# A graph network on one core: dense share of three layers cut from eight column passes to seven, count tiles from 16 to 13 places

## Chip, cores and metric

The kernel runs on one core of a Trainium2 chip. The metric is the device time of one execution in microseconds (us), as the median of several executions; lower is better. All times below are us unless marked ns.

## What is computed

The input is a graph of N = 6250 nodes with 256 features each and E = 100000 edges, sorted by destination. Four layers run one after another. Cut to what matters:

```python
# layer 0: one message per edge, from the source's row and the relation's row
m = clifford_linear(h[src] * rel[edge_type], msg_w, msg_b) * gate[edge_type]
m = m * (deg_src[src] * deg_dst[dst]) ** -0.5
x = layernorm(x + clifford_linear(h + segment_sum(m, dst), upd_w, upd_b))
# layers 1 to 3: mean of the neighbours' rows; the third is added to x and normalised
mean = segment_sum(h[src], dst) / max(deg, 1)
h = relu(mean @ Wl.T + bl + h @ Wr.T)      # no relu in layer 3
out = layernorm(x + h)
```

Layers 1 to 3 add up, for every destination, the rows of the same sources: the same sparse matrix of edge counts (source by destination) times a table of node rows.

## The kernel before, in words

Edges are cut into 782 **chunks** of 128 and chunks into 196 **groups** of 4. Nodes are cut into 49 **blocks** of 128. `one_round_layer(k)` (L1231 on) writes one layer as a static sequence of **slots** for every engine. The constants stand at the head: `PASSES, PASS_COLS, LAST_COLS = 8, 512, 256` and `CHUNK_W = 16`.

**Two ways to sum.** In layers 1 to 3 the destinations are divided at D0 = N - ((PASSES - 1) * 512 + 256). Below D0 the sum is sparse: for each of the first G0 groups, GpSimd gathers 4 x 128 rows of the table by indirect DMA (L1485, ring of 4 groups), ScalarE makes their high part (L1622), VectorE the low part (L1827) and a matrix of window places (L1738), and TensorE does 8 products of 256 columns (L2015, `sums`). Every third group the window is turned and added to the sum `agg` (L2028, L1785). From D0 on the sum is dense: a table of edge counts, made once in layer 0, is loaded tile by tile (L1538, 512 KB), widened by ScalarE (L1635), and multiplied with the node rows split in two parts by ScalarE (L1632) and VectorE (L1835). One dense **unit** is one block of sources against the 512 columns of one pass: 4 products (L2055). A pass is 49 units. The last pass has 256 columns. With PASSES = 8 that is D0 = 2410 and G0 = 78; the 392 units are laid over slots 1 to 68 by `unit_slot`, 8 of them before slot 0; slots 69 to 77 have a group each and no unit. A block of nodes whose sum is complete is finished on TensorE by 4 + 4 products (L2104, L2077), on VectorE (L1884 on) and stored by SyncE (L1519). `start` holds the slot in which each node block begins. In layer 3 node rows also pass a layer norm, use 5 work tiles, and block j starts 10 slots after block j - 5 at the earliest.

**Layer 0** has a slot for each of the 196 groups. In a slot TensorE does three sets of 8 relation products (L1992, `relation`), 8 products that sum the messages of the group before (L2008, `sums`), and the products that count edges (L2041, `count_product`). GpSimd issues 4 gathers of node rows (L1485) and one of relation rows (L1491). VectorE multiplies (L1757).

**Counting.** Each of the last ND = NCH - 4 * G0 chunks (470 with G0 = 78) is counted once: VectorE writes one-hot matrices `lo_hot` (L1795, 128 places) and `key_hot` (L1796, KEYS = 13 * CHUNK_W * 4 = 832 places: 13 tiles of source blocks, CHUNK_W destinations counted from the chunk's first, 4 source blocks); TensorE multiplies them in two products of 448 and 384 columns into banks 2 and 3; ScalarE copies both banks to bf16 (L1656, `stage_count`); VectorE adds the 832 columns into a ring (L1815, `count_add`), from which SyncE stores 64 finished columns at a time (L1547). `count_product(i)` waits until ScalarE has copied count i - 1 out of the banks. Counts have two places in a slot, an even and an odd position. Between them on TensorE's queue lie `relation(s, 1)` and `relation(s, 2)`; on ScalarE's queue the copies of the odd position come first in the next slot, then `type_offs` (three instructions, L1599), then the copies of the even position.

```python
quad = [i for i in range(ND if first else 0) if i * NG // ND == position // 2]
return quad[-1:] if position % 2 else quad[:-1]
```

So a slot has 2 or 3 counts: with three, two of them stand directly behind each other at the even position. With ND = 470, 78 slots have three counts and 118 have two.

A chunk whose destinations span more than CHUNK_W places would send the whole program down another, many-round path (the branch at L2166); this is tested on the chip from the data.

Of the kernel before, what the change touches and what calls it, by code (L numbers as in the profile page):

```python
# [53 lines left out]
SEG_RING = 1024  # L54
ACT_HOTS = 3
POOL_REL = ((0,),)
PASSES, PASS_COLS, LAST_COLS = 8, 512, 256
COUNT_RING, STORE_COLS = 256, 64
ROW_PAIRS = 2
HALF, HALVES = 2, 3  # L60
RING0, RING = 4, 4
CHUNK_W = 16
HTILE = 4
AHEAD = 4
ATILES = 2
# [9 lines left out]
def ceil_div(a, b):  # L75
    return (a + b - 1) // b


def gnn_program(nc, x, src, dst, typ, rel, msg_w, msg_b, upd_w, upd_b, gate_w, gate_b,
# [13 lines left out]
    NG = ceil_div(NCH, GC)  # L93
# [17 lines left out]
    ND = NCH - C0  # L111
    NDP = NG * GC - C0
    TPW = ceil_div(NB, HTILE)
    HPW = ceil_div(NB, HALF)
    KEY_W = CHUNK_W * HTILE
    KEYS = TPW * KEY_W
# [13 lines left out]
    def chunk_dst_below(c):  # L130

        return int(SLOPE / GC * c + SLACK) + 2 + CHUNK_W

# [14 lines left out]
    with ExitStack() as ctx:  # L148
# [3 lines left out]
        def sb(name, shape, dt=F32, scope=None):  # L152
            return (scope or ctx).enter_context(nc.sbuf_tensor(name, shape, dt))
# [32 lines left out]
        def lent_seg(name, rows=P):  # L186
            at = row_w["block_rows"] + sum(w for n, w in list(seg_w.items())[:list(seg_w).index(name)])
            return rows_arena[0:rows, at:at + seg_w[name]]
# [158 lines left out]
        with nc.Block() as block:  # L347
# [160 lines left out]
            def _(dve):  # L508
# [39 lines left out]
                def violations():  # L548
# [3 lines left out]
                    for rows, c0, c1 in real:  # L552
                        if c1 > c0:
# [6 lines left out]
                            dve.tensor_scalar(chunk_out[0:rows, 1, c0:c1], chunk_pos[0:rows, 1, c0:c1],  # L560
                                              float(HTILE * (CHUNK_W - 1)), None, ALU.is_gt)
                    dve.tensor_scalar(chunk_row[:, 0, 0:ND], hi4[0:1, 0, 0:ND], 0.0, None, ALU.is_lt)
# [668 lines left out]
        def one_round_layer(k):  # L1231
# [7 lines left out]
            first, final = k == 0, k == 3  # L1239
# [61 lines left out]

            def counts_at(position):

                quad = [i for i in range(ND if first else 0) if i * NG // ND == position // 2]
                return quad[-1:] if position % 2 else quad[:-1]

            halves = ((0, HT0), (HT0, TPW))

            def chunks_for_store(k):

                return next((i for i in range(ND) if chunk_dst_at_least(C0 + i) >= D0 + STORE_COLS * (k + 1)), ND)
# [45 lines left out]
            with ExitStack() as tmp:  # L1357
# [20 lines left out]
                if first:  # L1378
# [16 lines left out]
                    key_hot = lent_seg("key_hot").bitcast(BF16).rearrange("p (r w) -> p r w", r=COUNT_HOTS)  # L1395
                    count_ring = sb("fcount", [P, TPW, (COUNT_RING + CHUNK_W) * HTILE], BF16, tmp)
                    overhang = count_ring[:, :, COUNT_RING * HTILE:(COUNT_RING + CHUNK_W) * HTILE]
                    for k in range(LAPS, STORES):
                        assert chunks_for_store(k - LAPS) <= first_touch[k]
                        if k % LAPS == 0:  # L1400
                            assert (chunk_dst_below(C0 + chunks_for_store(k) - 1) < D0 + STORE_COLS * (k + LAPS) - CHUNK_W)
                    for w in range(windows):
# [74 lines left out]
                with nc.Block() as block:  # L1477
# [110 lines left out]
                    def _(act):  # L1588
# [79 lines left out]
                        for s in range(slots):  # L1668
                            if first:
                                evacuate(s)  # L1670
                                for i in counts_at(2 * s - 1):
                                    stage_count(i)
                                if s + 2 < NG:
                                    type_offs(s + 2)
                                for i in counts_at(2 * s):
                                    stage_count(i)
                                for b in at(s, 2):
                                    act.wait_ge(s_vT, b + 1)
                                    if b >= 2:
                                        act.wait_ge(s_o, b - 1)  # L1680
                                    act.copy(vT[:, b % 2, :], vec_bank(b)).then_inc(s_vT_cp, 1)
                                if s + 2 < NG:
                                    type_hots(s + 2)
                                for b in at(s, 4):
                                    sqrt_var(b)
                                for b in at(s, 1):
                                    act.wait_ge(s_rdeg, b + 1)
                                    act.activation(ddst[:, b:b + 1], rdeg[:, b:b + 1], ACT.Sqrt).then_inc(s_ddst, 1)
# [509 lines left out]
```

## Time and profile before

| | us |
|---|---|
| median of 3 executions | 3751.43 (3744.13 to 3765.73) |
| the profiled execution | 3742.32 |
| its span in the trace | 3739.9 |
| TensorE busy | 3068.5 (82%) |
| VectorE busy | 2511.5 (67%) |
| ScalarE busy | 2338.9 (63%) |
| GpSimd busy | 2147.2 (57%) |

The profile is of one execution. "Busy" is the union of an engine's instructions; PE is TensorE's products and PEld its weight loads, DVE is VectorE, ACT is ScalarE, POOL is GpSimd, SP is SyncE. A busy share is an average over stages, so the stages have to be read one by one. L numbers are lines of the kernel. "<-" before an engine and a line names what released a wait.

### The profile page before, as it was taken

The page shows a single profiled execution, that of the slowest core. Times are in us where ns is not written, and L with a number is a line of the kernel's source. Part 1 is how long each engine was busy: PE and PEld are TensorE (multiplying, and loading weights), DVE is VectorE, ACT ScalarE, POOL GpSimd, SP SyncE. Part 2 cuts the span into 40 slices and gives each one's busy share as a digit, 9 for nine tenths or more (in the row PEclk, how much of TensorE's full clock was granted, in tenths as well). Part 3 has the DMA queues.
Part 4 walks back from the last instruction along what each step waited for, and adds up shares of the span by engine and source line. Part 5 has one row for each costly group of instructions (what it writes and reads, how often), then busy time and mean ns, then how long its engine had stood idle before and what let it go on. Part 6 is the DMA issues. An engine that isn't in the chain of part 4 may idle for free. (4 is left out here: it accounts for less than half of the span.)

```text
span 3739.9 us, 55957 instructions
## 1 busy us (share of the span) xinstructions
PE 3068.5 (82%) x17027; PEld 2597.1 (69%) x17027; DVE 2511.5 (67%) x5700; ACT 2338.9 (63%) x4157; POOL 2147.2 (57%) x1993
## 2 busy tenths in 40 slices
PE   5467878878787877777769999968999977999985
PEld 4356766767666666666648888857888866877774
DVE  8857777777777777777745566554565664666676
ACT  1066666656665666656638778747777756777761
POOL 5266666666665666666526556555555555555551
PEclk6589999999998999999979999989999988999998
DMA  4244555554454544544446556546556547555552
GB/s 125 80 129 132 152 138 146 140 135 133 131 141 133 139 133 133 143 133 134 126 160 218 179 180 193 161 138 223 179 183 185 179 118 240 189 184 180 179 156 79
DMA packets 345442, 575.72 MB, mean 154 GB/s; under 512 B 44709, under 2 KB 242678, under 8 KB 345142
## 3 DMA queue, kind: packets, MB, share of 16 engines
q1 hardware_dynamic: 249753, 316.82, 27.6%
q0 software_dynamic: 91872, 252.80, 24.3%
q8 instruction: 143, 2.34, 0.3%
q10 hardware_dynamic: 3517, 2.48, 0.2%
q14 instruction: 157, 1.29, 0.1%
HBM read 487.13 MB, written 84.78 MB: 153 GB/s over the span
## 5 line engine op out<-in xcount | busy, mean ns | idle before, releaser
L1485 POOL DMA_INDIRECT rows_arena<-table_h,src_idx x936 | 992.1, 1060 | 813.5 <-DVE row_pairs L1827 469.8
L1485 POOL DMA_INDIRECT rows_arena<-table_scaled_x,src_idx x782 | 883.8, 1130 | 581.7 <-DVEq L1761 337.6
L2055 PE MATMUL bank<-wide_counts,h_pairs 128*128 128x512 f32 (+1 forms) x4704 | 1074.2, 383 | 112.9 <-ACT wide_counts L1635 59.5
L2055 PEld LDWEIGHTS bank<-wide_counts,h_pairs 128*128 128x128 f32 x4704 | 845.1, 192 | 284.6 <-issue 92.5
L1992 PE MATMUL bank<-rel_pairs,ftype_hot 125*128 125x258 f32 x4688 | 749.5, 309 | 52.4 <-issue 52.4
L1835 DVE TENSOR_TENSOR h_pairs<-rows_arena,h_pairs 128x512 fp32r<-128x512 f32 x600 | 399.5, 681 | 483.7 <-ACT h_pairs L1632 341.2
L1992 PEld LDWEIGHTS bank<-rel_pairs,ftype_hot 125*128 125x128 f32 x4688 | 658.2, 201 | 85.6 <-issue 57.5
L1635 ACT CAST wide_counts<-rows_arena 128x1024 fp32r<-128x1024 bf16 (+1 forms) x600 | 634.5, 1057 | 16.9 <-DMA rows_arena<-edge_counts 15.4
L1656 ACT CAST rows_arena<-bank 128x448 bf16<-128x448 f32 (+1 forms) x940 | 426.5, 506 | 275.9 <-remote 103.7
L1632 ACT CAST h_pairs<-rows_arena 128x512 fp32r<-128x512 f32 x600 | 367.5, 613 | 366.0 <-PE bank L2055 210.2
L2041 PE MATMUL bank<-rows_arena 128*128 128x448 bf16 (+1 forms) x940 | 261.7, 362 | 328.2 <-ACT rows_arena L1656 248.7
L1613 ACT ACTIVATE ftype_hot<-rows_arena,ones 125x384 fp32r<-125x384 f16 x588 | 318.5, 605 | 233.3 <-PE bank L1992 165.1
L2008 PE MATMUL bank<-rows_arena 128*128 128x258 f32 x1564 | 397.5, 399 | 0.0
L1827 DVE TENSOR_TENSOR row_pairs<-rows_arena,row_pairs 128x1024 fp32r<-128x1024 f32 x234 | 282.3, 1207 | 140.2 <-ACT row_pairs L1622 105.6
L1815 DVE TENSOR_TENSOR fcount<-fcount,rows_arena 128x832 bf16 x470 | 276.7, 589 | 138.1 <-issue 62.0
L1757 DVE TENSOR_TENSOR rows_arena<-bank,rows_arena 128x257 f32<-128x257 f32 x586 | 232.8, 416 | 201.8 <-PE bank L1992 112.9
L2008 PEld LDWEIGHTS bank<-rows_arena 128*128 128x128 f32 x1564 | 311.4, 202 | 60.3 <-issue 5.5
L1599 ACT ACTIVATE rows_arena<-rows_arena,type_neg 125x384 f16<-125x384 int32 x588 | 319.9, 616 | 47.1 <-DMA rows_arena<-in_edge_type_dram 46.9
L2015 PE MATMUL bank<-row_pairs,rel_pairs 128*128 128x256 f32 x1872 | 291.7, 300 | 56.5 <-DVE row_pairs L1827 45.4
L2041 PEld LDWEIGHTS bank<-rows_arena 128*128 128x128 bf16 x940 | 58.1, 99 | 400.3 <-issue 319.5
L2015 PEld LDWEIGHTS bank<-row_pairs,rel_pairs 128*128 128x128 f32 x1872 | 250.6, 197 | 73.4 <-issue 69.9
L1622 ACT CAST row_pairs<-rows_arena 128x1024 fp32r<-128x1024 f32 x234 | 244.9, 1048 | 79.9 <-DMA rows_arena<-table_h,src_idx 58.0
(186 smaller groups left out, 3266.7 us busy)
## 6 DMA issues: line engine op xcount, KB each, us to landing
rows_arena<-edge_counts SPq DMA_DIRECT2D x273, 512.0 KB
edge_counts<-fcount SPq DMA_DIRECT2D x60, 832.0 KB
rows_arena<-in_edge_type_dram SPq DMA_DIRECT2D x195, 187.5 KB
rows_arena<-table_h SPq DMA_DIRECT2D x36, 512.0 KB
rows_arena<-table_h,src_idx POOLq DMA_INDIRECT x936
rows_arena<-table_scaled_x,src_idx POOLq DMA_INDIRECT x782
table_h<-chunk_info SPq DMA_DIRECT2D x96, 128.0 KB
rows_arena<-edge_counts SPq DMA_DIRECT2D x39, 256.0 KB
```

The costliest lines, as they stand in the source:

```text
L1485: pool.indirect_dma_start(out=rows[:, g % ring, c, :], out_offset=None, in_=table[:, :], in_offset=bass.IndirectOffsetOnAxis(ap=src_idx[:, ...
L1599: last = act.activation(type_off[:, kk, 0:n], types_i[:, g % TYPES, 0:n], ACT.Abs, bias=type_neg[:, kk:kk + 1])
L1613: last = act.activation(type_hot[:, g % 2, kk, 0:n], type_off[:, kk, 0:n], ACT.Relu, bias=ones[0:RP, 0:1], scale=-1.0)
L1632: act.copy(h_pairs[:, v % HALVES, 0, 0:n, :], h_res[:, b:b + n, :]).then_inc(s_half_hi, 1)
L1635: act.copy(wide_counts[:, v % HALVES, 0:n, 0:cols], count_tile[:, t % ATILES, 0:cols, b % HTILE:b % HTILE + n].rearrange("p c b -> p b c") ...
L1656: last = act.copy(staged[:, i % STAGES, lo:hi, :].rearrange("p t w -> p (t w)"), bank[2 + h][:, 0:(hi - lo) * KEY_W])
L1835: dve.tensor_tensor(h_pairs[:, v % HALVES, 1, 0:n, :], h_res[:, b:b + n, :], h_pairs[:, v % HALVES, 0, 0:n, :].bitcast(F32), ALU.subtract) ...
L1992: last = pe.matmul(relation_bank[r % 3][:, 0:RW], type_hot[:, g % 2, kk, i * P:(i + 1) * P], rel_pairs[:, kk, part, :], start=(kk == 0 and ...
L2008: last = pe.matmul(seg_bank[w % 2][:, 0:sum_cols], hot[:, g % HOTS, c, :], msg[:, g % MSGS, c, 0:sum_cols], start=(g % GW == 0 and c == 0) ...
L2015: last = pe.matmul(seg_bank[w % 2][:, 0:sum_cols], hot[:, g % HOTS, c, :], row_pairs[:, g % ROW_PAIRS, part, c, :], start=(g % GW == 0 and ...
L2041: last = pe.matmul(bank[2 + h][:, 0:(hi - lo) * KEY_W], lo_hot[:, i % COUNT_HOTS, :], key_hot[:, i % COUNT_HOTS, lo * KEY_W:hi * KEY_W], s ...
L2055: last = pe.matmul(bank[2 + h][:, 0:cols_of(w)], h_pairs[:, v % HALVES, part, b % HALF, h * P:(h + 1) * P], wide_counts[:, v % HALVES, b % ...
```

## The change

Two constants and the placing of the counts change; all else follows from them.

```diff
-PASSES, PASS_COLS, LAST_COLS = 8, 512, 256
+PASSES, PASS_COLS, LAST_COLS = 7, 512, 256
...
-CHUNK_W = 16
+CHUNK_W = 13
...
             def counts_at(position):
 
-                quad = [i for i in range(ND if first else 0) if i * NG // ND == position // 2]
-                return quad[-1:] if position % 2 else quad[:-1]
+                return [i for i in range(ND if first else 0) if i * 2 * NG // ND == position]
```

What follows from the formulas of the kernel: D0 becomes 2922, G0 94 (376 chunks), the units 343, laid over slots 1 to 84; ND becomes 406; KEYS 13 * 13 * 4 = 676, with the two count products 364 and 312 columns wide; the count table has 3328 columns, stored 64 at a time, 52 stores and not 60. Of 392 positions 14 have two counts and 378 have one.

## Rows read from the trace of the kernel before

**Rows 1.** Busy time by stretch: setup left out, layer 0, 1, 2, 3.

```profile
core 0: us, PE busy (x) PEld busy (x) DVE busy (x) ACT busy (x) POOL busy (x), PEclk, DMA share, GB/s
200.00:1920.00 1720.00, 1351.87 (x7989) 1147.34 (x7988) 1262.54 (x3484) 1067.84 (x2322) 1065.42 (x960) 0.93 0.50 134
1920.00:2506.00 586.00, 534.26 (x2734) 452.22 (x2734) 340.76 (x547) 421.78 (x602) 333.47 (x312) 0.96 0.59 181
2506.00:3098.00 592.00, 536.46 (x2734) 453.94 (x2734) 341.24 (x548) 422.34 (x602) 333.68 (x312) 0.96 0.58 179
3098.00:3740.00 642.00, 546.35 (x2734) 460.50 (x2734) 410.32 (x791) 411.35 (x602) 324.98 (x312) 0.94 0.55 175
```

**Rows 2.** Waits between 200 and 1920 us: total us, times, longest.

```profile
POOL rows_arena L1485 <- DVEq L1761: 337.6, 129, 9.0
PEld bank L2041 <- issue: 319.5, 180, 8.5
PE bank L2041 <- ACT rows_arena L1656: 248.7, 143, 8.1
```

**Rows 3.** TensorE in order of time, layer 0, 1178 to 1202 us.

```profile
1184.28 0.53 PE L2041 MATMUL bank<-rows_arena 128*128 128x448 bf16 x2
1184.64 1.91 PE L2008 MATMUL bank<-rows_arena 128*128 128x258 f32 x8
...
1188.73 0.53 PE L2041 MATMUL bank<-rows_arena 128*128 128x448 bf16 x2
1191.47 0.85 PE L2041 MATMUL bank<-rows_arena 128*128 128x448 bf16 x2 [2.22 <-ACT rows_arena L1656]
1191.87 3.53 PE L1992 MATMUL bank<-rel_pairs,ftype_hot 125*128 125x258 f32 x16
1195.24 0.53 PE L2041 MATMUL bank<-rows_arena 128*128 128x448 bf16 x2
1195.61 1.91 PE L2008 MATMUL bank<-rows_arena 128*128 128x258 f32 x8
...
1201.53 0.82 PE L2008 MATMUL bank<-rows_arena 128*128 128x258 f32 x3
```

**Rows 4.** Line L2008 over the whole trace: ns min/median/max, first and last start.

```profile
L2008 PE MATMUL bank<-rows_arena x1564: 378/381/639, 214.8 to 1887.9; 128*128 128x258 f32 x196
```

**Rows 5.** Groups by line, 560 to 1560 us: busy, mean ns, idle before.

```profile
L1485 POOL DMA_INDIRECT rows_arena<-table_scaled_x,src_idx x461 | 525.6, 1140 | 325.9 <-DVEq L1761 204.3 <-issue 121.7
L1656 ACT CAST rows_arena<-bank 128x448 bf16<-128x448 f32 (+1 forms) x554 | 251.3, 505 | 159.5 <-remote 57.2 <-DVE fcount L1815 37.8 <-PE bank L2041 35.7
L1815 DVE TENSOR_TENSOR fcount<-fcount,rows_arena 128x832 bf16 x276 | 162.4, 589 | 81.9 <-issue 34.2 <-DVE fcount L1806 22.8 <-ACT rows_arena L1656 16.1
L1796 DVE TENSOR_SCALAR rows_arena<-iota_key,chunk_info 128x832 bf16<-128x832 f16 x276 | 120.0, 435 | 0.0
L1491 POOL DMA_INDIRECT rows_arena<-table_relations,type_idx x115 | 117.1, 1018 | 35.0 <-issue 35.0
```

**Rows 6.** TensorE in order of time, layer 1, 2033 to 2056 us.

```profile
2034.20 1.18 PE L2015 MATMUL bank<-row_pairs,rel_pairs 128*128 128x256 f32 x8
2035.22 5.62 PE L2055 MATMUL bank<-wide_counts,h_pairs 128*128 128x512 f32 x24
2040.67 0.38 PE L2028 MATMUL bank<-ident,dst_f 128*128 128x128 f32 x2
2040.81 1.19 PE L2015 MATMUL bank<-row_pairs,rel_pairs 128*128 128x256 f32 x8
...
2054.01 1.02 PE L2104 MATMUL bank<-wT_msg,arena 128*128 128x256 f32 x4
2054.87 1.03 PE L2077 MATMUL bank<-wT_upd,type_idx 128*128 128x256 f32 x4
2055.73 0.38 PE L2068 MATMUL bank<-ident,rows_arena 128*128 128x128 f32 x2
2055.87 0.37 PE L2015 MATMUL bank<-row_pairs,rel_pairs 128*128 128x256 f32 x1
```

**Rows 7.** GpSimd's groups in layer 1, 1921 to 2506 us, then 2453 to 2481.

```profile
L1485 POOL DMA_INDIRECT rows_arena<-table_h,src_idx x312 | 333.5, 1069 | 287.7 <-DVE row_pairs L1827 149.2 <-issue 80.7 <-POOLq L697 57.8
...
L1485 POOL DMA_INDIRECT rows_arena<-table_h,src_idx x21 | 24.1, 1149 | 6.4 <-issue 6.4
```

**Rows 8.** ScalarE's groups in layer 1, 2000 to 2400 us.

```profile
L1635 ACT CAST wide_counts<-rows_arena 128x1024 fp32r<-128x1024 bf16 (+1 forms) x150 | 166.6, 1110 | 0.3 <-DMA rows_arena<-edge_counts 0.3
L1632 ACT CAST h_pairs<-rows_arena 128x512 fp32r<-128x512 f32 (+1 forms) x150 | 91.7, 611 | 79.4 <-PE bank L2055 48.0 <-issue 18.3 <-remote 8.8
L1622 ACT CAST row_pairs<-rows_arena 128x1024 fp32r<-128x1024 f32 x53 | 55.7, 1050 | 4.6 <-ACT wide_counts L1635 3.4 <-issue 1.1
```

**Rows 9.** TensorE in order of time, layer 3: its last L2015.

```profile
3672.98 2.05 PE L2015 MATMUL bank<-row_pairs,rel_pairs 128*128 128x256 f32 x8 [0.36 <-DVE row_pairs L1827]
```

**Rows 10.** TensorE in order of time, layer 1, 1990 to 2002 us.

```profile
1996.58 1.19 PE L2015 MATMUL bank<-row_pairs,rel_pairs 128*128 128x256 f32 x8
1997.91 2.09 PE L2055 MATMUL bank<-wide_counts,h_pairs 128*128 128x512 f32 x8 [0.15 <-DVEq L1848]
1999.84 1.11 PE L2015 MATMUL bank<-row_pairs,rel_pairs 128*128 128x256 f32 x8
```

## The prediction, made before the changed kernel ran

> **What bounds the kernel now.** I read busy time by stretch first, because the four layers have different limits [rows 1]. After some 200 us of setup, layer 0 takes 1720 us and layers 1, 2 and 3 take 586, 592 and 642.
>
> In layers 1 and 2 TensorE is busy 534 of 586 us and 536 of 592. In order of time it runs without a gap [rows 6]: 24 products of 512 columns (6 dense units) from 2035.22 to 2040.67, the window's turn, then the 8 products of a sparse group. From start to start a unit costs 5.45/6 = 0.91 us, a group 2035.22 - 2034.20 = 1.02, a window's turn 0.14, and the products of a node block 2055.73 - 2054.01 = 1.72, with the turn of its rows 1.86. So TensorE's sum of work sets these layers' length, except at the head and in the last nine slots, which have a group and no dense unit. There the gathers set the pace: between 2453 and 2481 us GpSimd issued 21 of them with 24.1 us busy and only the issue gaps (6.4 us) between [rows 7], 1.45 us each, so 5.8 us a group; over the whole layer it is 1.07 us and a gap of 0.30, 5.5 us a group, against slots that are 7 to 8 us long.
>
> In layer 0 no engine is full: TensorE 1352 of 1720, VectorE 1263 [rows 1]. Slots follow each other from 214.8 to 1887.9 us [rows 4], 8.6 us each. The waits name the place [rows 2]: the count products wait longest of all TensorE's work, 249 us for ScalarE's copy of the count before. In order of time [rows 3] a first count product stands at 1188.73, the second at 1191.47 behind 2.22 us of idling: the bank is free only after ScalarE's copy, which is queued behind other work. That slot, from one L2008 to the next (1184.64 to 1195.61), took 10.97 us; the next, with two counts, 5.92. I took all starts of L2008 between the first and the last [rows 4], left out the few at either end, and sorted the steps by the number of counts: 76 steps with three counts average 9.83 us, 115 with two average 7.79, and the 39 of these that also follow a two-count step 7.70. So it is no debt paid by the neighbour. In the idle time before a count product, the second of a direct pair has 2.06 us on average (78 of them), all others 0.3 to 0.5.
>
> **Layer 0 after the change.** ND falls from 470 to 406 while the slots stay 196. There remain 14 slots with a direct pair; 64 slots go from three counts to two. Each gives 9.83 - 7.79 = 2.04 us: **131 us**. That holds the removed work and the removed wait together.
>
> The counts that stay are narrower, 676 columns for 832. By width a fifth (0.1875) would go from: TensorE's pair of 0.53 us [rows 3], 0.10 us; ScalarE's two copies of 0.505 [rows 5], 0.19; VectorE's 0.435 + 0.589 [rows 5], 0.19. With 406 counts that is at most 78 us, if all of ScalarE's or VectorE's time lay on the path, and nothing if it lies beside other work. In a two-count slot TensorE's share is surely on the path and has a fixed part, so I take 0.06 x 406 = **24 us**.
>
> Against it stands the gather queue. A slot's five gathers cost 4 x (1.14 + 0.30) + 1.02 + 0.30 = 7.1 us [rows 5]. Slots now average 8.6, so the queue idles (204 of 1000 us, waiting for a free ring place). Afterwards they would average some 7.7, and the quick ones (5.9 in rows 3) can no longer live off the lead gained in slow ones. I charge **15 us**, between none and 59 us (0.3 us for each of the 196 slots). Layer 0: 131 + 24 - 15 = **140 us less**. All else in it is unchanged: same slots, same node starts; eight count stores fewer on SyncE's queue, which had time (DMA share 0.50). The counts' order is the same, only positions move.
>
> The Trainium skill (SBUF — State Buffer, section "Who interferes with whom") says that VectorE's `tensor_scalar` can, in its two-port modes, lock GpSimd out, and so hold up its gathers. The rows lean that way, 1140 ns a gather in layer 0 with L1796 beside it, 1069 in layer 1 without. By that rule the fewer and narrower L1796 shorten gathers, at most 0.07 x 782 = 55 us of GpSimd's time as an estimate; the sum would be the same 140 or, without the charge above, 155.
>
> **Layers 1 and 2.** One pass of 49 units goes: 49 x 0.91 = 44.6 us of TensorE. Sixteen groups come, 16 x 1.02 = 16.3, and 6 window turns, 0.8. Net -27.5 where TensorE is full. The nine slots behind the last unit stay nine, with as many node blocks behind slot 84 as before behind slot 68 (9), so head and tail keep their length. ScalarE follows: 25 widenings (1.11) and 25 splits (0.61) go, 43 us; 16 casts of 1.05 come, 17 [rows 8]. It stays below TensorE. VectorE's exchange is about even.
>
> The cover gets thinner, though. Units per slot fall from 6 to 4: such a slot has 4 x 0.91 + 1.02 + 0.2 = 4.9 us of TensorE, and 6.7 with a node block; the gathers need 5.5. Slots without a node block are then shorter than their gathers. The ring of four groups evens this out over some slots; slots 0 to 24, with 5 node blocks, average 5.3, so nearly the gather pace. Slots 82 to 84 have 6 short units (half of 0.91 each) and a group, 3.8 us, and fall 1.7 us short each. I charge 5 us a layer in all, between none and 20. So **-22 us** each.
>
> **Layer 3** has the same -27.5, but the node blocks are spaced. Behind the last group's products (3672.98, [rows 9]) 16 blocks start in slots 78 on and take until 3740: 67 us, 4.2 each. With 94 groups nine remain behind, so 7 x 4.2 = 29 us leave the tail. Six of them move into the stretch where TensorE is full: +6 x 1.86 = 11. With the same charge of 5: -27.5 - 29 + 11 + 5 = **-40 us**.
>
> **Sum.** 140 + 22 + 22 + 40 = 224 less. Against the profiled execution (3742.3, span 3739.9) that gives 3518. The median shown is 3751.4, 0.24% above it, which would give 3527; I say **3525**. A change within 0.5% can't be told from none here.
>
> **Rivals.**
>
> *A, the pair's wait is only moved.* The 2.04 us may be mere slack that returns as a wait elsewhere, most likely on the gather ring. Then layer 0 gives only TensorE's removed work: 64 x 0.53 + 24 = 58 us instead of 140, giving 3607. Against: two-count steps in a row hold 7.70. For: GpSimd's 7.1 leaves little. Chance 0.15.
>
> *B, gathers pace layers 1 to 3.* If the ring evens out nothing, every slot costs at least 5.5 us: some 45 slots short by 0.6 and about ten at pass boundaries (1 to 3 units) short by 2 to 3, some 50 us a layer, which eats all of 27.5. Charged by the layers' 22, 22 and 11 (the tail of layer 3 still shortens), the time is 3580. For: 5.8 us a group in the tail. Against: a slot of 2 units took 3.26 us (1996.58 to 1999.84) with 0.15 of idling [rows 10], so the ring does even out. Chance 0.15.
>
> *C, slower.* 64 more gathers a layer in less time might make each gather slower, by memory traffic (DMA share 0.59 already). Layer 1 would be 376 gathers x p + 26 us around. Layer 0 and layer 3's tail give about 56 per layer, so the point from which it decides is 376p + 26 = 646, p = 1.65 us for a gather with its gap; it is 1.37 now and 1.45 when packed. With p = 1.75 each layer takes 684 and the total is about 3870. Against: the counts' 6.8 MB per pass go, and 8.4 MB of rows come, little net. Chance 0.03. The Trainium skill (DMA: Bandwidth & Descriptors, "Anatomy of one DMA — SWDGE (gpsimd) path") fits a GpSimd-issued DMA as 2.0 us + bytes / 436e3; one after another, a 128 KB gather would by that estimate take 2.3 us and a group 9.2. The trace has 5.5 to 5.8, so they overlap, and the rule isn't binding here.
>
> *D, no effect:* the data could break the 13 places and take the many-round path. The inputs as drawn have at most 11 destinations in a counted chunk (last minus first is 10), so I give it nothing. Other ways to no change: 0.02.
>
> *E, more than the sum:* narrower counts are worth up to 78 us and the charges nothing: 131 + 78 + 27.5 + 27.5 + 45 = 309, 3441. Chance 0.15.
>
> **Numbers.** The forecast has 0.50. The range takes in most of E and both A and B alone: **3450 to 3620**. Faster 0.95 (forecast, A, B, E), same 0.02, slower 0.03.
>
> **What would show it.** Layer 0 near 1580 us; waits of L2041 for L1656 down from 249 to under 100; the step of two counts 7.6 to 7.8. Layers 1 and 2 near 565, layer 3 near 600, with a tail behind the last L2015 of 38 us. Wrong it would be if L2015 waited for L1827 by some 50 us a layer (B), if a gather's mean rose past 1.3 us (C), or if two-count steps took over 8.2 (A).

## The result, and the profile after

The changed kernel takes **3830.94 us** (median of 10 executions, 3790.07 to 3848.37) against 3748.89 for the kernel before beside it (10, 3724.67 to 3765.73): a ratio of **1.020, 95% interval 1.0161 to 1.0238**. It is slower; the forecast was 3525, faster by 6%. The profiled execution took 3818.8 us, 76.5 above the one of before; the forecast sum was 224 below it.

Lines from L1304 on have numbers one lower than before: L2041 is L2040, L2015 is L2014, L2008 is L2007, L1485 is L1484, L1656 is L1655.

Busy time by stretch of the changed kernel (layer 0, 1, 2, 3), answering to [rows 1]:

```profile
core 0: us, PE busy (x) PEld busy (x) DVE busy (x) ACT busy (x) POOL busy (x), PEclk, DMA share, GB/s
...
200.00:1888.00 1688.00, 1333.26 (x7854) 1149.64 (x7854) 1134.09 (x3279) 951.98 (x2188) 1026.47 (x959) 0.90 0.49 132
1888.00:2521.00 633.00, 535.25 (x2678) 447.37 (x2678) 357.32 (x559) 402.15 (x574) 397.27 (x377) 0.91 0.55 170
2521.00:3156.00 635.00, 536.07 (x2678) 449.68 (x2678) 358.23 (x559) 401.26 (x574) 398.85 (x377) 0.91 0.55 169
3156.00:3813.00 657.00, 539.21 (x2678) 450.70 (x2678) 423.32 (x802) 391.27 (x574) 408.80 (x376) 0.90 0.56 173
```

Layer 0 lost 32 us where 140 were forecast, layers 1 and 2 gained 47 and 43 where -22 each were forecast, layer 3 gained 18 where -40 was: [rows 1] counts layer 3 up to the span's end, and up to the point used here, some 3 us before it, it took 639 before (3098 to 3737) and 657 now. "Gained" is time added. TensorE has 56 products less in layer 1 and is busy just as long, 535 us: its granted clock fell from 0.96 to 0.91, and it stands idle 98 us instead of 52.

The waits of layer 0, changed kernel (engine and line, what it waited for: us in all, times, longest), answering to [rows 2]:

```profile
POOL rows_arena L1484 <- DVEq L1760: 346.6, 125, 9.1
PEld bank L2040 <- issue: 279.6, 152, 7.1
PE bank L2040 <- ACT rows_arena L1655: 210.2, 100, 8.9
...
ACT rows_arena L1655 <- remote: 199.9, 54, 7.8
DVE rows_arena L1756 <- remote: 178.6, 73, 6.6
...
ACT ftype_hot L1612 <- remote: 98.9, 40, 7.9
```

and the same three of the kernel before, which the prediction had left unread:

```profile
ACT rows_arena L1656 <- remote: 103.7, 30, 6.9
DVE rows_arena L1757 <- remote: 71.8, 37, 6.1
ACT ftype_hot L1613 <- remote: 63.6, 29, 3.8
```

"Remote" is what the view prints where an engine waited and no instruction ended shortly before it was released. All three lines wait for TensorE: the copy of a count for its products, VectorE's product for a relation sum, ScalarE's matrix for its buffer. The rows of this kind add up to 282 us in layer 0 before and 565 after, in layer 1 to 18 and 120, in layer 2 to 0 and 18, in layer 3 to 9 and 82. Layer 2 lost as much as layer 1 with hardly such a row, so they point to the trouble but don't measure it.

What such a wait is stands in order of time. Changed kernel, layer 1, 2229 to 2239 us, all engines; columns are start, length, engine and line, and in brackets the idle time before and its releaser:

```profile
2229.57 0.94 POOL L1484 DMA_INDIRECT rows_arena<-table_h,src_idx  x1 [0.30 <-issue]
...
2229.89 0.38 PE L2067 MATMUL bank<-ident,rows_arena 128*128 128x128 f32 x2
...
2231.06 1.09 PE L2054 MATMUL bank<-wide_counts,h_pairs 128*128 128x512 f32 x4
...
2236.13 0.94 POOL L1484 DMA_INDIRECT rows_arena<-table_h,src_idx  x1 [0.30 <-issue]
2237.28 0.37 ACT L1700 COPY type_idx<-bank 128x256 f32<-128x256 f32 x1 [6.03 <-remote]
2237.37 0.95 POOL L1484 DMA_INDIRECT rows_arena<-table_h,src_idx  x1 [0.30 <-issue]
...
2237.80 0.66 PE L2067 MATMUL bank<-ident,rows_arena 128*128 128x128 f32 x2 [5.65 <-issue]
```

ScalarE's L1700 copies what the two turns of L2067 wrote. They ended at 2230.28 by the record; the increment of their semaphore is recorded at **2237.26**, 7 us later, and 0.02 us after it ScalarE copies and the others resume. VectorE and ScalarE have nothing else ready, TensorE runs dry, and only GpSimd works on, gather after gather with its 0.30 us between. The granted clock falls with it. Windows 2222 to 2230, 2230 to 2236 and 2236 to 2248 us, PEclk third from the end:

```profile
2222.00:2230.00 8.00, 8.00 (x41) 6.67 (x40) 5.44 (x8) 5.43 (x9) 6.48 (x6) 1.00 0.72 224
2230.00:2236.00 6.00, 2.15 (x15) 1.62 (x13) 1.83 (x2) 1.05 (x1) 4.61 (x5) 0.92 0.61 214
2236.00:2248.00 12.00, 7.68 (x24) 6.38 (x25) 5.55 (x8) 7.50 (x11) 5.82 (x6) 0.50 0.35 105
```

So here a late signal costs the stall and then half speed (the lower level, 1.2 GHz) for at least these 12 us.

I set every increment by a TensorE instruction in layers 1 to 3 beside its recorded end. On time it is 14 ns behind; VectorE's and ScalarE's are some 9 to 13 ns behind. The trace lacks some of the increments, so the shares below move by a few points with the way of pairing, their order doesn't. The ends of TensorE's records are modelled, so whether its products or only their signals are late can't be told; the waiters get them late either way. Share of TensorE's signals over 0.7 us late, by how long GpSimd had issued gathers without a break when the instruction ended:

| unbroken gathers for | before | after |
|---|---|---|
| 0 to 3 us | 4% of 332 | 14% of 158 |
| 3 to 6 us | 3% of 133 | 17% of 118 |
| 6 to 12 us | 13% of 62 | 48% of 145 |
| 12 to 25 us | 64% of 80 | 78% of 209 |
| over 25 us | 69% of 13 | 92% of 84 |
| all of layer 1 / layer 0 | 13% / 28% | 42% / 40% |

The theory, called T in what follows: **the gathers GpSimd issues, above all in long unbroken runs, make TensorE's signals late, and this drag ate the gain**. The change issues 64 gathers more in each of layers 1 to 3, with 4 units of cover per slot where there were 6, so its runs are longer.

### The profile page after: what moved, and what is told of

Read it like the earlier page. It is cut to its first block and busy times, and to the rows that moved or that the text cites. A ratio compares the mean times of both kernels' runs of the same rounds, so it can differ in the third digit from the quotient of the medians.

```text
span 3816.8 us, 54777 instructions
## 1 busy us (share of the span) xinstructions
PE 3044.6 (80%) x16731; PEld 2581.4 (68%) x16731; DVE 2428.7 (64%) x5529; ACT 2165.0 (57%) x3945; POOL 2320.6 (61%) x2185
## 5 line engine op out<-in xcount | busy, mean ns | idle before, releaser
L1484 POOL DMA_INDIRECT rows_arena<-table_h,src_idx x1128 | 1205.3, 1069 | 728.1 <-issue 348.5
L1484 POOL DMA_INDIRECT rows_arena<-table_scaled_x,src_idx x782 | 847.5, 1084 | 593.8 <-DVEq L1760 346.6
L2054 PE MATMUL bank<-wide_counts,h_pairs 128*128 128x512 f32 (+1 forms) x4116 | 999.1, 395 | 170.2 <-ACT wide_counts L1634 66.2
L2054 PEld LDWEIGHTS bank<-wide_counts,h_pairs 128*128 128x128 f32 x4116 | 758.9, 199 | 340.5 <-issue 153.6
L1834 DVE TENSOR_TENSOR h_pairs<-rows_arena,h_pairs 128x512 fp32r<-128x512 f32 (+1 forms) x525 | 352.3, 680 | 480.2 <-ACT h_pairs L1631 294.9
L1631 ACT CAST h_pairs<-rows_arena 128x512 fp32r<-128x512 f32 (+1 forms) x525 | 320.9, 611 | 422.5 <-PE bank L2054 163.8
L1634 ACT CAST wide_counts<-rows_arena 128x1024 fp32r<-128x1024 bf16 (+1 forms) x525 | 550.4, 1048 | 13.1 <-DMA rows_arena<-edge_counts 10.9
L1655 ACT CAST rows_arena<-bank 128x364 bf16<-128x364 f32 (+1 forms) x812 | 315.1, 440 | 302.5 <-remote 199.9
L1826 DVE TENSOR_TENSOR row_pairs<-rows_arena,row_pairs 128x1024 fp32r<-128x1024 f32 x282 | 342.1, 1214 | 159.2 <-ACT row_pairs L1621 92.1
L2014 PE MATMUL bank<-row_pairs,rel_pairs 128*128 128x256 f32 x2256 | 365.7, 305 | 89.8 <-issue 47.9
L2040 PE MATMUL bank<-rows_arena 128*128 128x364 bf16 (+1 forms) x812 | 199.9, 330 | 287.7 <-ACT rows_arena L1655 210.2
L2007 PE MATMUL bank<-rows_arena 128*128 128x258 f32 x1564 | 422.1, 418 | 0.0
L2014 PEld LDWEIGHTS bank<-row_pairs,rel_pairs 128*128 128x128 f32 x2256 | 314.1, 202 | 113.7 <-issue 107.8
L2007 PEld LDWEIGHTS bank<-rows_arena 128*128 128x128 f32 x1564 | 318.8, 211 | 58.9 <-issue 1.4
L2040 PEld LDWEIGHTS bank<-rows_arena 128*128 128x128 bf16 x812 | 50.2, 100 | 340.8 <-issue 279.6
L1814 DVE TENSOR_TENSOR fcount<-fcount,rows_arena 128x676 bf16 x406 | 205.8, 507 | 112.9 <-issue 65.0
```

Of the source, the lines that this page charges most:

```text
L1484: pool.indirect_dma_start(out=rows[:, g % ring, c, :], out_offset=None, in_=table[:, :], in_offset=bass.IndirectOffsetOnAxis(ap=src_idx[:, ...
L1631: act.copy(h_pairs[:, v % HALVES, 0, 0:n, :], h_res[:, b:b + n, :]).then_inc(s_half_hi, 1)
L1634: act.copy(wide_counts[:, v % HALVES, 0:n, 0:cols], count_tile[:, t % ATILES, 0:cols, b % HTILE:b % HTILE + n].rearrange("p c b -> p b c") ...
L1655: last = act.copy(staged[:, i % STAGES, lo:hi, :].rearrange("p t w -> p (t w)"), bank[2 + h][:, 0:(hi - lo) * KEY_W])
L1826: dve.tensor_tensor(row_pairs[:, g % ROW_PAIRS, 1, :, :], rows[:, g % ring, :, :], row_pairs[:, g % ROW_PAIRS, 0, :, :].bitcast(F32), ALU. ...
L1834: dve.tensor_tensor(h_pairs[:, v % HALVES, 1, 0:n, :], h_res[:, b:b + n, :], h_pairs[:, v % HALVES, 0, 0:n, :].bitcast(F32), ALU.subtract) ...
```

## The experiments

Each ratio is to the kernel before on the same chip, with its 95% interval. "Late" is the share of TensorE's signals over 0.7 us late. Inserted lines shift the line numbers of some runs: L1487 and L1494 below are gathers of GpSimd, L1495 a memset. Layer 0 takes 1687 to 1739 us in the profiles of the kernels below that leave it as it was, on different chips; a difference of that size between two layers 0 is firm only where the ratio bears it out.

### Which part of the change costs

```diff
# w13_only                     # p7_only                  # p7_w13_oldplaces
-CHUNK_W = 16                  -PASSES, ... = 8, ...      both constants,
+CHUNK_W = 13                  +PASSES, ... = 7, ...      counts_at as before
```

> Eight passes, 13 places, counts placed as before: layers 1 to 3 are untouched, layer 0 has the same 470 counts, each a fifth narrower. Theory T (late signals: TensorE's semaphore signals reach the engine that waits for them microseconds late while GpSimd issues gathers without a pause for more than some 6 us, so whatever shortens a slot below the time of its gathers is given back): 10 to 35 us less, and layers 1 to 3 within 5 us of before, with unexplained ('remote') waits as few as before there (27 us). Theory S (my sum: layer 0 is paced by the counting work itself): 0.06 x 470 = 28 us less at least, up to 90. Both allow 30; over 60 less would speak for S.

> Seven passes, 16 places, counts placed as before (quad rule): 64 counts fewer in layer 0, 16 more groups in layers 1 to 3. T: layers 1 to 3 come out as in the changed kernel (633, 635, 662 against 586, 592, 642: +110), layer 0 about 30 us less, so +70 to +90 in all. Theory G (gathers merely arrive late, TensorE waits for rows and nothing else): the same +110 in layers 1 to 3, but with L2015 waiting for L1827 by over 60 us more in all; and layer 0 loses the 131 us of the prediction, so -20 in all.

> The changed kernel with the quad rule of before for the places of counts. If the new places are what costs layer 0 its gain (rival P), this is 60 to 100 us faster than the changed kernel. T: within 20 us of the changed kernel (+2% against before).

Measured: narrower counts alone 1.0072 (1.0050 to 1.0094); seven passes alone 1.0176 (1.0134 to 1.0218); both with the old placing 1.0181 (1.0133 to 1.0229), no different from the whole change, so the placing does nothing. Seven passes make layers 1, 2 and 3 630, 635 and 660 us long (586, 592 and 639 before) and layer 0 1672, 48 us less than before: about as T said (T had 30 less there), not as G, whose L2015 would have waited longer. The surprise is layer 0 with narrower counts and nothing else:

```profile
200.00:1961.00 1761.00, 1356.77 (x7984) 1163.16 (x7982) 1205.57 (x3485) 1005.15 (x2320) 1032.35 (x960) 0.90 0.48 131
```

41 us longer than [rows 1], with VectorE and ScalarE relieved by 57 and 63 us, and "remote" waits of 477 us for 282. The medians are 24 us apart, and an untouched layer 0 profiled on the same chip (the kernel with more gathers, next) took 1725, 36 less. So less work made the layer longer, by 24 to 41 us, and no gather was added to it. Neither theory had that: S said 28 less at least, T 10 to 35 less.

### More gathers, in the kernel before

```diff
+# layers 1 to 3, once a group (234 in all), into floats that nobody reads
+pool.indirect_dma_start(out=more, in_=table[:, :], in_offset=src_idx[:, g * GC]).then_inc(s_more, 16)
```

In `more_small_gathers` the same gather fetches 256 bytes of each row instead of 1 KB; in `more_32_row_gathers` 32 rows instead of 128; in `more_plain_loads` SyncE loads 128 rows of 1 KB by a plain DMA instead; in `fill_work` GpSimd writes 128x256 zeros with a memset instead.

> The kernel before, with one more gather per group in layers 1 to 3 (234 in all, 128 rows of 1 KB each as the others, into a tile nobody reads; each waits for the landing of the one before it). No engine but GpSimd has anything more to do, and nobody waits for these rows. A group then costs GpSimd 5 x 1.37 = 6.9 us, against slots of 7 to 8 us where TensorE is full. T: long unbroken runs of gathers, so TensorE's signals come late: 'remote' waits in layers 1 to 3 rise from 27 to over 150 us, TensorE's granted clock there falls from 0.95 towards 0.91, and the time rises by 80 to 180 us. G: only the nine slots at each layer's end, where gathers set the pace, get longer: 27 x 1.37 = 37 us, at most 50, and no late signals in the middle of a layer.

> As the run with more gathers (one more per group in layers 1 to 3 of the kernel before, +215 us), but with rows of 256 bytes and not 1 KB: as many instructions, descriptors and packets, a quarter of the bytes. If the bytes moved are what makes TensorE's signals late (TB), +40 to +80; if it is GpSimd's issuing or the number of packets (TI), +170 to +230.

> The kernel before with one more gather of 32 rows of 1 KB, read by nobody, in each group of layers 1 to 3 (234 in all; one of 128 rows cost 215 us, one of 128 quarter rows 207). If what costs is the gather instruction that GpSimd works through, it costs the same, 150 to 215 us. If it is the number of rows (descriptors) that the gather makes, a quarter: about 50 us, ratio 1.014.

> The kernel before with one more plain load of 128 rows of 1 KB for each group of layers 1 to 3, issued from SyncE's queue and read by nobody (234 in all), paced by the landing of the group two slots earlier. Same bytes and nearly the same number of descriptors as the extra gather that cost 215 us, but no work for GpSimd. If the cost lies in GpSimd's making of gathers: within 15 us of before, the share of TensorE's signals over 0.7 us late stays near 0.13. If it lies in memory or DMA traffic: 100 us or more.

> The kernel before with a GpSimd memset of 128x256 after each group's gathers in layers 1 to 3 (234 in all, some 0.3 us each and a wait on the one before) instead of a gather. GpSimd is busier, but issues nothing more. T in either form: within 15 us of before. If any work of GpSimd at all makes TensorE late (TP), +30 or more.

| added, 234 times | ratio | us each |
|---|---|---|
| gather of 128 rows x 1 KB | 1.0575 (1.0535 to 1.0614) | 0.92 |
| gather of 128 rows x 256 B | 1.0566 (1.0515 to 1.0617) | 0.89 |
| gather of 32 rows x 1 KB | 1.0542 (1.0507 to 1.0577) | 0.88 |
| plain load of 128 rows x 1 KB | 0.9986 (0.9958 to 1.0015) | 0 |
| memset on GpSimd | 0.9955 (0.9931 to 0.9978) | below 0 |

(us each: the difference of the medians, 215.3, 207.6 and 205.3, by 234.) The first is above the 80 to 180 us that T had said, but far from the 37 of G; the "remote" rows of layers 1 to 3 sum to 227 us. A quarter of the bytes costs the same, a quarter of the rows too, though a full gather makes 48 packets and either small one 32; as much data by plain loads costs nothing. What counts is the gather as an instruction of GpSimd. A plain DMA issued by GpSimd wasn't run, so whether it is the gathering or the issue of any DMA from GpSimd stays open. Layers 1 to 3 with the gathers of 32 rows, then with the plain loads:

```profile
1887.00:2540.00 653.00, 557.31 (x2734) 463.06 (x2734) 341.96 (x548) 422.51 (x602) 402.15 (x391) 0.92 0.53 166
2540.00:3196.00 656.00, 563.01 (x2734) 463.13 (x2734) 341.13 (x547) 422.87 (x602) 401.77 (x391) 0.92 0.53 165
3196.00:3906.00 710.00, 569.35 (x2734) 472.75 (x2734) 411.00 (x791) 411.93 (x602) 400.13 (x390) 0.90 0.51 162
```

```profile
1904.00:2485.00 581.00, 531.61 (x2734) 451.81 (x2734) 341.09 (x548) 421.66 (x602) 334.19 (x312) 0.96 0.63 200
2485.00:3070.00 585.00, 532.06 (x2734) 451.73 (x2734) 341.43 (x549) 422.10 (x602) 332.34 (x313) 0.96 0.62 199
3070.00:3708.00 638.00, 547.94 (x2734) 461.16 (x2734) 410.45 (x791) 411.55 (x602) 326.76 (x312) 0.94 0.60 192
```

The loads move 200 GB/s at a clock of 0.96; the small gathers move fewer bytes, 166 GB/s, and stall TensorE. Nor is it the gathers' pace. GpSimd's groups in layer 1 with the 32-row gathers:

```profile
L1487 POOL DMA_INDIRECT rows_arena<-table_h,src_idx x313 | 328.8, 1050 | 283.1 <-DVE row_pairs L1838 116.8 <-issue 86.6 <-POOLq L697 79.6
L1494 POOL DMA_INDIRECT rows_arena<-table_h,src_idx x78 | 74.0, 949 | 23.9 <-issue 23.5 <-DMA rows_arena<-table_h,src_idx 0.4
```

It still idles 117 us because VectorE hasn't freed a place in the ring: the queue has room, and the layer is 67 us longer all the same. Nor is it GpSimd's busy time: 402 us here; with two memsets a group (below) it is 392, and that layer takes 573 us and not 653.

### Fewer gathers, in both kernels

The fourth gather of every group is left out in all four layers, and `rows_full` counts three. Everything else remains, also the products with the rows that are then not fetched, so what falls away is 429 gathers in the kernel before and 477 in the changed one.

```diff
-for c in range(chunks_of(g)):
+for c in range(min(3, chunks_of(g))):
     pool.indirect_dma_start(out=rows[:, g % ring, c, :], ...)
```

> The kernel before with the gather of the fourth chunk of every group left out, in all four layers (its rows keep what lies there, so the sums are other numbers; every other instruction is there). A slot has 4 instead of 5 gathers in layer 0 (5.7 us for 7.1) and 3 instead of 4 in layers 1 to 3 (4.1 us for 5.5). T: the runs of gathers break up, TensorE's late signals go: layer 0 from 1720 to 1580 to 1640, layers 1 and 2 to about 560 to 575 (their tails alone give 9 x 1.37 = 12 each). G: only the tails, -40 in all, since elsewhere the gathers were in time.

> The changed kernel with the same gather left out. If the gather load is what gives the gain back (T), then this must be faster than the kernel of before with 3 gathers by about what the prediction's sum says, 130 to 220 us; layer 0 near 1480, layers 1 and 2 near 540. If the sum was wrong for other reasons (the work of the counts was not what paced layer 0), the two differ by less than 60 us.

> Layer 0's part of the change alone (13 places for destinations, old positions, eight passes), with the gather of each group's 4th chunk left out in all layers. With all gathers it made layer 0 some 40 us longer than before. If that loss is the gathers' drag as well: layer 0 here 90 to 130 us under the 1539 us of the kernel before with the same gathers left out, and total near ratio 0.90 to 0.91. If narrower counts cost something by themselves: layer 0 at or above 1539 and ratio 0.93 or more.

> The part in layers 1 to 3 alone (seven passes, 16 places), with the gather of each group's 4th chunk left out in all layers. By the sum: layers 1 and 2 near 532 (the changed kernel's 532 and 533), layer 3 near 559. Layer 0 has then seven passes' counts of 16 places: 55 fewer counts than before and no narrower ones; if the forecast's 2.04 us for each count less holds without the gathers' drag, near 1539 - 64 x 2.04 + what narrower counts gave, 1430 to 1450; total ratio 0.88 to 0.89.

Busy time by stretch, kernel before and then changed kernel, each with three gathers:

```profile
200.00:1739.00 1539.00, 1302.38 (x7988) 1112.62 (x7986) 1249.60 (x3485) 1068.62 (x2321) 882.52 (x767) 0.96 0.50 133
1739.00:2293.00 554.00, 525.69 (x2734) 449.10 (x2734) 340.14 (x548) 421.80 (x602) 258.28 (x234) 0.98 0.55 173
2293.00:2850.00 557.00, 525.67 (x2734) 449.02 (x2734) 340.74 (x549) 422.24 (x602) 258.55 (x235) 0.98 0.55 172
2850.00:3458.00 608.00, 536.22 (x2734) 454.51 (x2734) 409.39 (x791) 411.05 (x602) 250.52 (x234) 0.96 0.53 168
```

```profile
200.00:1619.00 1419.00, 1241.15 (x7860) 1080.03 (x7859) 1122.27 (x3282) 955.97 (x2193) 847.68 (x768) 0.97 0.52 139
1619.00:2151.00 532.00, 498.36 (x2678) 429.08 (x2678) 356.43 (x558) 401.62 (x574) 305.80 (x282) 0.97 0.58 179
2151.00:2684.00 533.00, 498.19 (x2678) 429.19 (x2678) 356.52 (x558) 401.92 (x574) 305.99 (x282) 0.97 0.58 178
2684.00:3243.00 559.00, 505.63 (x2678) 434.35 (x2678) 421.54 (x803) 391.35 (x574) 311.06 (x282) 0.95 0.58 182
```

**This is the forecast's result**: 0.8769 (0.8744 to 0.8795) less 0.9323 (0.9294 to 0.9351) is 0.055, 208 us that the change is worth here, by layers -120, -22, -24 and -49, and within the 130 to 220 expected. The kernel before gains more by its own missing gathers than T had said: layer 0 at 1539 and not 1580 to 1640, layers 1 and 2 at 554 and 557 and not 560 to 575. TensorE's busy time in layer 1 falls by 27.3 us, the prediction's 27.5. Late are 1% and 2% in layer 1, and no "remote" wait is left there. With three gathers a group costs GpSimd some 4.1 us, so a limit by the gathers' pace would go too; this pair of runs shows what gave the gain back, gathers, and the runs above show by what way. In layer 0 "remote" rows remain; those of the changed kernel with three gathers:

```profile
PE bank L2040 <- ACT rows_arena L1655: 91.5, 64, 3.9
ACT ftype_hot L1612 <- remote: 88.7, 37, 5.1
ACT rows_arena L1655 <- remote: 57.3, 22, 4.4
```

Such rows sum to 186 us where the kernel before has 50 with three gathers: what stands faster makes more signals late here too, and the change gives 120 and not 140.

The parts: narrower counts alone 0.9284 (0.9247 to 0.9320), layer 0 at 1526, 13 us under 1539; seven passes alone 0.8781 (0.8752 to 0.8811), layer 0 at 1437. So what the narrower counts cost with all gathers was the drag too, and of the 120 us the 64 counts fewer give 102 and the rest, narrower counts and new places, 18. The 13 and 18 us are differences of single profiles; the ratios of the kernels with and without narrower counts (0.9284 and 0.9323, 0.8769 and 0.8781) lie within each other's intervals, so that gain is small and not sure. I had expected 90 to 130 us from the narrower counts alone, which took them for most of layer 0's gain: that was wrong.

Against 3750 us, removing a gather is worth (1 - 0.9323) x 3750/429 = 0.6 us in the kernel before and (1.020 - 0.8769) x 3750/477 = 1.1 us in the changed one.

### Pauses between the gathers

```diff
+# before/after_pause_group: once a group, all layers. pause_each: 128x8, behind every gather
+pool.wait_ge(s_more, ...); pool.memset(more, 0.0).then_inc(s_more, 1)
+# fill_work_5: fill_work again. fill_work_twice: behind the second and the fourth gather
```

> The kernel before with a GpSimd memset of 128x256 (0.33 us) behind each group's gathers, now in layer 0 too (196 more). With the memset in layers 1 to 3 alone the time fell by 0.45% and the late signals in long runs of gathers became rarer. T with a pause as its cure (TC): layer 0 gains too, 10 to 40 us more, ratio 0.985 to 0.992. If the gain of the run before was chance: 0.998 to 1.005.

> The changed kernel with the same memset behind each group's gathers in all layers. GpSimd's group costs some 0.4 us more (6.0 in layers 1 to 3 against slots of 6.7, 7.5 in layer 0 against 8.6). TC: it gains more than the kernel before does, since its runs are longer: 40 to 100 us off 3825, ratio 0.99 to 1.01. If only fewer gathers per time help and not pauses (TR): 1.02 to 1.03, as the changed kernel or slower by GpSimd's added work.

> The changed kernel with a tiny GpSimd memset (128x8) and the wait for it behind every single gather of node rows, all layers. A gather with its gap goes from 1.37 to some 1.5 us, so a group of four to 6.0. TC: late signals nearly vanish in the middle of the layers (they need runs without any pause), ratio 0.96 to 0.99 in spite of the slower gathers. TR: ratio 1.03 or more.

> The kernel before with the same tiny memset behind every gather of node rows. TC: ratio 0.96 to 0.985. TR: 1.00 to 1.03.

> The kernel before with one memset of 128x256 on GpSimd behind each group's gathers in layers 1 to 3, once more and in more rounds (it gave 0.9955 before). If a pause between gathers helps TensorE's signals: 0.993 to 0.998. If the earlier gain was chance or the chip's: 0.998 to 1.002.

> The same with two such memsets in each group, behind the second and the fourth gather. If shorter unbroken runs of gathers are what helps: below the one with one memset, 0.988 to 0.995, and the stretches of 12 us and more without a pause become rare. If only the spacing of the ring matters, or the memset takes time that the gathers need: no better than with one.

| | ratio | layer 0, 1, 2, 3 |
|---|---|---|
| before, memset a group, all layers | 1.0001 (0.9973 to 1.0028) | 1739, 593, 588, 630 |
| after, memset a group, all layers | 1.0067 (1.0032 to 1.0103) | 1691, 620, 629, 633 |
| after, tiny memset and wait behind each | 1.0284 (1.0236 to 1.0332) | 1709, 646, 635, 668 |
| before, tiny memset and wait behind each | 1.0126 (1.0086 to 1.0166) | 1763, 587, 594, 644 |
| before, memset a group, layers 1 to 3, again | 0.9959 (0.9933 to 0.9985) | 1732, 580, 586, 637 |
| before, two a group, layers 1 to 3 | **0.9887 (0.9838 to 0.9935)** | 1739, 573, 577, 622 |

A break of 0.33 us in which GpSimd does other work gives some of the drag back in layers 1 to 3, in both kernels (the changed one goes from 1.020 to 1.007), and two breaks give more than one. Very short ones behind each gather make it worse; in layer 0 none helped. So the pause as a cure (TC) held for the changed kernel (0.99 to 1.01 expected) and for two memsets (0.988 to 0.995), and failed three times: in the kernel before with a memset in all layers (1.0001, for 0.985 to 0.992) and in both kernels with a break behind each gather (for 0.96 to 0.99). Layers 1 to 3 with two memsets a group, then GpSimd's groups in layer 1:

```profile
1939.00:2512.00 573.00, 529.77 (x2734) 451.86 (x2734) 340.41 (x548) 422.16 (x602) 391.51 (x468) 0.97 0.59 185
2512.00:3089.00 577.00, 529.67 (x2734) 450.89 (x2734) 340.83 (x548) 422.12 (x602) 390.88 (x468) 0.97 0.58 184
3089.00:3711.00 622.00, 542.40 (x2734) 459.32 (x2734) 410.86 (x791) 411.65 (x602) 392.16 (x468) 0.94 0.57 181
```

```profile
L1487 POOL DMA_INDIRECT rows_arena<-table_h,src_idx x312 | 340.6, 1092 | 215.3 <-DVE row_pairs L1836 92.4 <-issue 66.0 <-POOLq L697 56.9
L1495 POOL MEMSET rows_arena<- 128x256 f32 x156 | 51.4, 330 | 0.1
```

The same gathers and 51 us more work for GpSimd, and the layer is 13 us shorter; late in layer 1 are 7% for 13%. This version beats both kernels, by 1.1% and 3.1%. Within long stretches of GpSimd's work (over 12 us) 17 to 23% of the signals are late, where it was 64 to 69%. That speaks against GpSimd being busy as the cause of lateness.

It doesn't show that the run must be unbroken. With a tiny memset behind each gather there is no unbroken run left, and signals are late as before. What orders the signals in every trace, layer 0 too, is how many gathers ended in the 12 us before the TensorE instruction's end (share over 0.7 us late; each instruction is set beside the first increment recorded behind its end, which gives shares some points below those above):

| gathers in the 12 us before | up to 6 | 7 | 8 | 9 and more |
|---|---|---|---|---|
| before, layers 1 to 3 | 0% | 1% | 29% | 81% |
| before, layer 0 | 7% | 20% | 49% | 69% |
| after, layers 1 to 3 | 5% | 17% | 48% | 85% |
| after, layer 0 | 17% | 28% | 60% | 75% |
| before, tiny memset behind each, layers 1 to 3 | 1% | 4% | 34% | 72% |
| before, two memsets a group, layers 1 to 3 | 0% | 3% | 14% | 54% |
| after, three gathers, layers 1 to 3 | 1% | 1% | 5% | 27% |

So dense gathers go with late signals, at the same density the tiny break changes little, and the break of 0.33 us lowers the share. In the kernel before, 67 signals of layers 1 to 3 fall in the last column, in the changed one 207. Density isn't all of it: with three gathers a group the same count goes with fewer late signals. The 12 us are a choice for this count, no measure of the chip.

## Why the prediction was wrong

**The step that failed** is how the gathers were costed. The prediction charged them as a queue with a pace: 15 us in layer 0, "between none and 59 us (0.3 us for each of the 196 slots)", and 5 us for the thinner cover in each of the others, "between none and 20". That was the wrong term: the gathers' price was taken from the time that GpSimd spends on them, and their effect on TensorE stood at nothing without a reason. What 64 more gathers in a layer cost is 64 x 0.9 = 58 us by the runs with extra gathers, and it isn't paid in the gather queue but by TensorE, in late signals and the lost clock. The gap between forecast and profile is 108, 69, 65 and 58 us by layers, 300 in all; the 0.9 us a gather covers 174 of the 192 in layers 1 to 3. Layer 0's 108 has no gather added; it is the same 978 gathers in less time, which the runs with three gathers bring down to 20 (-120 for -140).

**The sum of work was about right.** Taken at three gathers: layers 1 and 2 -22 and -24 for -22, layer 3 -49 for -40, layer 0 -120 for -140, of it 102 for the 64 counts (131 forecast) and 18 for the narrower ones (24 forecast; 18 is one profile's, and the ratios don't bear it out). Layer 3's tail shortened even in the full kernel, by 22 us where 29 were forecast: its last L2014 products start at 3771.7 and the span ends at 3816.8, 45 us for the 38 said and the 67 of before.

**The signs named beforehand.** L2040 waits 210 us for L1655, not under 100; with three gathers 91.5. The two-count slots average 8.24 us (178 of them; median 7.63, 24 over 11), past the 8.2 named for A, but the median held, and a few long stalls lift the mean; that they are late signals is inferred from the "remote" rows, not shown step by step. A's figure for layer 0, 58 us less, is nearer to the measured 32 than the forecast's 140, and without the gathers' drag layer 0 gave 120. B would show L2014 waiting for L1826 by 50 us more a layer; it waits 5.2 us in layer 1, and GpSimd still idles 102 us for a free ring place there. C's sign was a gather's mean over 1.3 us; it is 1.06 in layer 1, for 1.07. **C had the right side and the wrong price**: gathers did cost what the change gave, but by slowing the others, not themselves. It had a chance of 0.03; the outcome lies outside the range, and the chance of slower should have been far larger, since the waits marked "remote" of 282 us stood in layer 0 of the kernel before and nothing in the argument said what they were.

The rule cited from the Trainium skill (SBUF — State Buffer, "Who interferes with whom"), that VectorE's two-port work holds GpSimd up, fits a gather's mean in layer 0 falling from 1130 to 1084 ns with fewer and narrower L1795. It is 782 x 0.046 = 36 us of GpSimd's time and brought nothing. The same section's table gives TensorE no port in common with GpSimd; the harm measured here runs from GpSimd's gathers to TensorE's signals.

**Open.** Why the signals come late: the trace shows when a semaphore goes up, not what holds it back. Why a break must have some length to help, and why none helped in layer 0, wasn't settled. Nor was what a plain DMA from GpSimd would cost, or memsets that take as long as a gather one by one. One gather for all four chunks of a group wasn't tried; each here takes one column of `src_idx`.

## What to carry to other kernels

Give each indirect gather a price of its own for the whole kernel, from a run with one unread gather added per step: here 0.9 us of the total each, with a queue that still idles, so trading 28 us of TensorE work for 64 gathers a layer is a loss. Look for waits whose releaser the profile can't name before trusting a sum of work; here they meant that signals arrive late, though layer 2 had late signals with hardly such a row. Where gathers must stay, break up their stream with other GpSimd work and measure it: here it gave 0.4% and 1.1% in layers 1 to 3, and nothing in layer 0.

## What the runs showed of the hardware that was not expected

- TensorE's semaphore increments, 14 ns behind an instruction's recorded end when on time, come up to some 7 us late (2230.28 to 2237.26) while GpSimd issues indirect gathers densely: in layers 1 to 3 of the kernel before 0% are over 0.7 us late where up to 6 gathers ended in the 12 us before, 29% with 8 and 81% with 9 and more. In the same layers VectorE's and ScalarE's stay at some 9 to 13 ns.
- The cost goes by gather instruction: 0.92, 0.89 and 0.88 us for 128 rows of 1 KB, 128 of 256 bytes and 32 of 1 KB. As much data by plain loads from SyncE's queue costs nothing at 200 GB/s, and 128x256 memsets on GpSimd gain 0.4% (one a group) and 1.1% (two).
- Less work can cost time: narrower counts alone made layer 0 24 to 41 us longer with all gathers (ratio 1.0072, 1.005 to 1.0094) and no longer with three of four (1526 us for 1539).
